# A fourth table looked up exactly in an eight-core recommendation tower

### What does this kernel compute?

```python
e = jnp.stack([tbl_0[ids[:, 0]], ..., tbl_26[ids[:, 26]]], axis=1)   # 27 tables, rows of 128 fp32
interactions = jnp.einsum('bfd,bgd->bfg', e, e).reshape(B, 27 * 27)
z = jnp.concatenate([bottom, interactions[:, TRIL_IDX]], axis=1)     # pairs below the diagonal
h = jnp.concatenate([z, bottom], axis=1)
h = jnp.maximum(h @ W_top1 + b_top1, 0.0)
h = jnp.maximum(h @ W_top2 + b_top2, 0.0)
y = h @ W_top3
```

### What does the change do?

Table 3 joins the tables that are multiplied as they stand. It therefore has no high or low part, and the parts of tables 4 to 12 each move one slot forward among the four part slots. VectorE makes all ten masks of the third group ahead of low part 4, and the later masks and lows stand in a new order; the high parts stand ahead of other copies; the masks and the gathers have new counts; transpose (0, 1) stands between lookups 7 and 8.

```diff
-DIRECT = (0, 1, 2)
+DIRECT = (0, 1, 2, 3)
...
-MASK_AFTER_GATHER = {(0, 4): 1, (1, 0): 2, (1, 4): 3, (2, 0): 4, (2, 2): 5, (2, 4): 6, (2, 9): 9, (3, 6): 12, (4, 0): 14}
+MASK_AFTER_GATHER = {(0, 4): 1, (1, 0): 2, (1, 4): 3, (2, 0): 4, (2, 2): 5, (2, 4): 6, (2, 9): 8, (3, 3): 10, (3, 6): 12, (4, 0): 14}
...
-MASKS_AND_LOWS = [("masks", 0, range(8)), ("masks", 1, range(8)), ("masks", 2, range(5)), ("low", 3),
-        ("masks", 2, range(5, 10)), ("low", 4), ("masks", 3, range(2)), ("low", 5), ("masks", 3, range(2, 7)), ("low", 6),
-        ("masks", 3, range(7, 10)), ("masks", 4, range(1)), ("low", 7), ("masks", 4, range(1, 2)), ("low", 8),
-        ("masks", 4, range(2, 5)), ("low", 9), ("masks", 4, range(5, 8)),
+MASKS_AND_LOWS = [("masks", 0, range(8)), ("masks", 1, range(8)), ("masks", 2, range(10)), ("low", 4), ("masks", 3, range(4)), ("low", 5), ("masks", 3, range(4, 6)), ("low", 6),
+        ("masks", 3, range(6, 10)), ("low", 7), ("masks", 4, range(2)), ("low", 8), ("masks", 4, range(2, 5)), ("low", 9),
+        ("masks", 4, range(5, 8)),
         ("low", 10), ("low", 11), ("low", 12)]
 
-HIGHS_BEFORE = {1: (3,), 2: (4, 5), 3: (6,), 4: (7,), 5: (8,), 7: (9, 10, 11), 9: (12,)}
-
-
-GATHER_AFTER = {6: ("mask", 1, 7), 7: ("mask", 2, 1), 8: ("low", 3), 9: ("mask", 2, 5), 10: ("mask", 2, 7),
-        11: ("low", 4), 12: ("low", 5), 13: ("mask", 3, 4), 14: ("low", 6), 15: ("mask", 3, 8),
-        16: ("low", 7), 17: ("low", 8), 18: ("mask", 4, 3), 19: ("low", 9), 20: ("mask", 4, 6),
-        21: ("mask", 4, 7), 22: ("low", 10), 23: ("low", 11), 24: ("lookup", 10), 25: ("lookup", 11), 26: ("lookup", 11),
+HIGHS_BEFORE = {3: (4,), 4: (5, 6), 5: (7,), 6: (8,), 7: (9,), 8: (10,), 9: (11,), 10: (12,)}
+
+
+GATHER_AFTER = {6: ("mask", 1, 7), 7: ("mask", 2, 1), 8: ("mask", 2, 5), 9: ("mask", 2, 8), 10: ("low", 4),
+        11: ("mask", 3, 2), 12: ("low", 5), 13: ("low", 6), 14: ("mask", 3, 8), 15: ("low", 7),
+        16: ("mask", 4, 0), 17: ("low", 8), 18: ("mask", 4, 3), 19: ("low", 9), 20: ("mask", 4, 6),
+        21: ("low", 10), 22: ("low", 11), 23: ("low", 12), 24: ("lookup", 10), 25: ("lookup", 11), 26: ("lookup", 11),
         27: ("lookup", 12)}
...
-        ... ("transpose", 0, 0), ("lookup", 7), ("lookup", 8), ("transpose", 0, 1), ("transpose", 0, 2),
+        ... ("transpose", 0, 0), ("lookup", 7), ("transpose", 0, 1), ("lookup", 8), ("transpose", 0, 2),
```

More of the change, by code:

```diff
@@ L130 @@
 WORK = [("spread", 0), ("spread", 1), ("spread", 2), ("spread", 3), ("spread", 4), ("spread", 5), ("spread", 6), ("lookup", 0), ("lookup", 1),
-        ("lookup", 2), ("lookup", 3), ("lookup", 4), ("lookup", 5), ("lookup", 6), ("transpose", 0, 0), ("lookup", 7), ("lookup", 8), ("transpose", 0, 1), ("transpose", 0, 2),
+        ("lookup", 2), ("lookup", 3), ("lookup", 4), ("lookup", 5), ("lookup", 6), ("transpose", 0, 0), ("lookup", 7), ("transpose", 0, 1), ("lookup", 8), ("transpose", 0, 2),
         ("lookup", 9), ("transpose", 0, 3), ("lookup", 10), ("lookup", 11), ("transpose", 0, 4), ("lookup", 12),
```

### What did one profiled run look like?

One profiled execution on the slowest core, in us unless ns is written; L12 is line 12 of the kernel. 1 busy time (PEld: TensorE's weight loads), 2 busy tenths in 40 slices (PEclk: granted clock), 3 DMA queues, 4 the chain that ended last, 5 costly groups with the idle time before them and its releaser, 6 DMA issues.

```text
span 71.2 us, 1615 instructions; the slowest of 8 cores (68.6 to 71.2 us)
## 1 busy us (share of the span) xinstructions
PE 62.4 (88%) x637; PEld 58.2 (82%) x637; DVE 46.5 (65%) x86; ACT 37.3 (52%) x63; POOL 40.3 (57%) x58
## 2 busy tenths in 40 slices
PE   4999999999549959599998999996989939999990
PEld 4998888889449949499996999784779929999970
DVE  3489999889799998999999700340874833211130
ACT  1589030446676478796599324950897820222220
POOL 3389999908852928567688999997008325000000
PEclk9999999999999999999999999999999999999999
DMA  0989999999999999878989359511102204000000
GB/s 3 171 131 262 297 284 290 304 324 332 293 279 267 261 322 297 322 170 223 292 256 317 121 137 281 77 46 37 37 0 54 52 18 106 9 9 0 0 0 1
DMA packets 5547, 11.90 MB, mean 167 GB/s; under 512 B 1654, under 2 KB 2630, under 8 KB 5539
## 3 DMA queue, kind: packets, MB, share of 16 engines
q1 hardware_dynamic: 4315, 9.73, 48.3%
q0 software_dynamic: 1120, 1.98, 11.7%
q10 hardware_dynamic: 104, 0.08, 0.4%
HBM read 11.40 MB, written 0.00 MB: 160 GB/s over the span
## 4 chain that ended last, share of the span: by engine, by line
PE 63%; DMA 12%; ACT 8%; SPq 5%; issue 5%; another core or an unknown queue 3%; DVE 0%
PE col_bank L652 15%; PE col_bank L649 12%; PE mlp_bank L649 10%; DMA stage<-in_hot_tables 10%; PE gram_bank L698 5%; SPq L427 5%; PE mlp_bank L686 4%; ACT pairs L481 4%; ACT eT L471 4%; PE col_bank L718 3%; PE col_bank L686 3%; DMA stage<-pairs 3%; PE gram_bank L673 2%; PE gram_bank L624 2%
## 5 line engine op out<-in xcount | busy, mean ns | idle before, releaser
L382 POOL DMA_INDIRECT rows<-in_tbl,idx x28 | 31.2, 1114 | 12.2 <-DVE parts L559 7.5
L552 DVE TENSOR_SCALAR mask<-pairs,rowid 128x512 fp32r<-128x512 f32 (+2 forms) x44 | 22.4, 565 | 1.3 <-issue 0.8
L466 ACT ACTIVATE parts<-stage 128x1024 fp32r<-128x1024 f32 (+1 forms) x10 | 11.6, 1171 | 8.1 <-DMA stage<-in_hot_tables 7.5
L649 PE MATMUL mlp_bank<-mask,parts 128*128 128x256 f32 x92 | 12.1, 287 | 2.8 <-DVE parts L559 1.7
L649 PEld LDWEIGHTS mlp_bank<-mask,parts 128*128 128x128 f32 x92 | 11.3, 191 | 3.5 <-DVE parts L559 1.9
L559 DVE TENSOR_TENSOR parts<-stage,parts 128x1024 fp32r<-128x1024 f32 (+1 forms) x10 | 13.3, 1347 | 0.5 <-issue 0.5
L649 PE MATMUL col_bank<-mask,parts 128*128 128x256 f32 x88 | 11.6, 286 | 0.7 <-ACT eT L471 0.7
L471 ACT ACTIVATE eT<-col_bank 128x256 f32<-128x256 f32 (+1 forms) x13 | 8.7, 720 | 6.1 <-PE col_bank L649 3.1
L649 PEld LDWEIGHTS col_bank<-mask,parts 128*128 128x128 f32 x88 | 10.9, 191 | 0.9 <-ACT eT L471 0.9
L652 PE MATMUL col_bank<-mask,stage 128*128 128x256 f32 x48 | 11.0, 391 | 0.0
L652 PEld LDWEIGHTS col_bank<-mask,stage 128*128 128x128 f32 x48 | 9.4, 198 | 1.4
(11 more groups left out here) (56 smaller groups left out, 55.6 us busy)
## 6 DMA issues: line engine op xcount, KB each, us to landing
stage<-in_hot_tables SPq DMA_DIRECT2D x7, 512.0 KB
stage<-in_hot_tables SPq DMA_DIRECT2D x5, 640.0 KB
stage<-in_hot_tables SPq DMA_DIRECT2D x2, 256.0 KB, 4.6
w<-in_w_pairs SPq DMA_DIRECT2D x2, 256.0 KB
stage<-in_w SPq DMA_DIRECT2D x1, 512.0 KB
rows<-in_tbl,idx POOLq DMA_INDIRECT x28
w<-in_w_bottom_a SPq DMA_DIRECT2D x1, 256.0 KB
stage<-in_w_bottom_b SPq DMA_DIRECT2D x1, 256.0 KB
```

The source lines that it names most:

```text
L382: pool.indirect_dma_start(out=rows_of(h, f), out_offset=None, in_=tables[GATHERED_TABLES[f]], in_offset=bass.IndirectOffsetOnAxis(ap=idx[: ...
L466: nc.scalar.activation(part_of(k, 0), stage_of(k), ACT.Copy).then_inc(high_made, 1)
L552: nc.vector.tensor_scalar(mask_of(n, c), ids_of(ks), row_of(ks[0], c), None, ALU.is_equal).then_inc(masks_made[n], 1)
L649: last = nc.tensor.matmul(out, part_of(k, part)[:, c * D:(c + 1) * D], one_hot, start=(c == 0 and part == 0), stop=(last_chunk and part == ...
```

### What were the times without the change?

| | before |
|---|---|
| time, median of 3 runs (range) | 72.92 us (72.29 to 73.5) |
| the profiled execution: time / span of its slowest core | 73.04 us / 71.2 us |
| spans of the 8 cores | 68.6 to 71.2 us |
| TensorE matmul busy | 62.4 us (88%) |
| VectorE busy | 46.5 us (65%) |
| ScalarE busy | 37.3 us (52%) |
| GpSimd busy | 40.3 us (57%) |
| HBM read | 11.40 MB, 160 GB/s over the span |
| chain that ended last | TensorE 63%, DMA 12%, ScalarE 8% |

### What was predicted before the run?

VectorE, not TensorE, was taken to pace the lookup stage. One gap closed, equal work put into it and a few tenths won in smaller gaps gave 72.6 us, range 71.6 to 73.8.

### Did it help?

The edit cost 1.9% of the run time.

| | before | after |
|---|---|---|
| time, median of 10 runs (range) | 72.83 us (72.29 to 73.5) | 74.45 us (73.56 to 75.75) |
| ratio to before | 1 | 1.0191, 95% interval 1.0123 to 1.0259 |
| the profiled execution: time / span of its slowest core | 73.04 / 71.2 us | 74.7 / 72.9 us |
| the eight spans | 68.6 to 71.2 us | 69.3 to 72.9 us |

A forecast was written before the change was run, and what follows sets the result against it.

The forecast's parts named there:

- The exact lookup costs 1.4 us more of TensorE and fills an old wait: Table 3's lookup on TensorE: 3.68 us instead of 2.26, from 16.9 to 20.6 us, filling the wait for low part 4.
- The VectorE time saved is not kept, low part 4 starts at about 18.8 us because high part 4 waits for a copy: ScalarE's copy of lookup 2 ends at 16.9 us, then high part 4 takes 1.3; low part 4 had started at 18.99.
- High part 5 comes late as well, 0.5 us idle: High part 5 waits for the copy of lookup 3, ends near 22.5 us; VectorE is ready at about 22.0 us.
- From there VectorE has the same work as before, less a 0.3 us gap, so low part 10 starts near 37.1 us: VectorE after the 0.5 us idle: tenth low part near 37.1 us instead of 36.98, tenth lookup near 38.3.
- without a break: VectorE in the lookup stage before the change: said to make the masks and low parts with no waits, setting the pace.
- Behind it TensorE and the late gathers keep their times: After the tenth lookup, near 38.3 us: TensorE and the late gathers were to keep their times.
- The way to slower: high parts queued behind copies come late more than once and add 1.5 us on VectorE, 74.5 us: ScalarE's high parts, behind its copies and table 8's load, delay VectorE; slower by over 2% had chance 0.15.
- The load of table 8: Load that must wait for lookup 3 (20.6 us); high parts queued behind it were part of the 74.5 us slower way.

### Why was the prediction wrong?

The forecast was 72.6 us, little change. Measured were 74.45 us, 1.0191 of before, outside the range of 71.6 to 73.8 us.

The main cause is the new order of ScalarE's early high parts. High part 4 now stands behind the copy of lookup 2, and high parts 5 to 8 behind later copies than before; VectorE therefore stood 1.60 us before low part 4. With high parts 4 to 8 alone put back to their old places, all the rest of the change kept, the kernel took 0.995 of before (0.9889 to 1.001): the loss is gone. The forecast had this wait in its sum and took it to cost nothing, as low part 4 would come no later than before; but it used up the lead that VectorE needed for the waits behind it: with high parts 4 to 8 back low part 10 came at 36.18 us on average instead of 37.38, though the wait for gather 14 was still there (1.02 us). By which path the order costs the whole 1.9% is shown only in part.

Point by point:

- *The exact lookup costs 1.4 us more of TensorE and fills an old wait.* Right: 3.62 us for 3.68 forecast, and table 4 began at 20.01 us instead of 20.53. The exact lookup alone, with the other orders of the kernel before, took 72.74 us against 73.17, too few runs for an interval but no sign of a loss.
- *The VectorE time saved is not kept, low part 4 starts at about 18.8 us because high part 4 waits for a copy.* Right: 18.46 us (before 18.99), and 18.27 on average over the cores.
- *High part 5 comes late as well, 0.5 us idle.* Wrong, but small: high part 5 was ready when VectorE came to low part 5. The wait near it, 0.27 us, stands before the mask ahead of it, which waits for gather 10.
- *From there VectorE has the same work as before, less a 0.3 us gap, so low part 10 starts near 37.1 us.* This is the step that failed: it put new waits at nothing. The first mask of the fifth group waits for gather 14, which the new list releases from a mask instead of low part 6; it ran beside low part 7, took 2.23 us instead of 1.04, and VectorE stood 1.03 us. The gap was not 0.3 us less but 0.7 us more. Low part 10 came at 37.65 us on the slowest core, 37.38 on average for 36.95 before. Nor did VectorE run "without a break" before: it had stood 0.51, 0.49 and 0.32 us. With both waits taken away (all high parts in their old places, and the mask waiting for gather 13) the kernel took 0.9922 of before (0.9853 to 0.9992).
- *Behind it TensorE and the late gathers keep their times.* Failed for the gathers. Gathers 21 to 23 now wait for low parts 10, 11 and 12; gather 23 stood 1.22 us for low part 12 on the slowest core, and the last gather started 1.0 us later on average (49.41 for 48.39). On the four cores with the slowest one the pair products began 0.86 us later, but from there to the end they took 25.62 us for 25.64: the stretch to the last transpose was 0.39 us longer (7.15 for 6.76), what follows 0.41 us shorter. So the longer span of these cores, 0.85 us, lies ahead of the pair products. The slowest core (5, where it was 4 before) lost more: ScalarE stood 2.65 us before the copy of lookup 9, high part 12 behind it came late, lookup 12 began at 43.84 us for 42.34, the pair products at 46.79 for 45.30, and the span was 1.7 us longer. The forecast had no such stop; but with high part 12 put ahead of that copy again, TensorE did not wait there and the kernel still took 1.0176 of before (1.0045 to 1.0308), so the stop is not shown to be the loss.
- *The way to slower: high parts queued behind copies come late more than once and add 1.5 us on VectorE, 74.5 us.* Its cause is borne out by the run with high parts 4 to 8 put back, and it had a chance of only 0.15. Its path is not: up to low part 10 VectorE waited for a high part once, and low part 10 came 0.43 us later on average, not 1.5. That 74.5 lies beside the measured 74.45 is partly luck. The load of table 8, which it also named, shows no wait.

One way was not considered at all: a core that falls behind meets other work. Removing the wait for gather 14 alone brought the pair products 1.0 us forward on average but the time only to 1.0133 of before (1.0032 to 1.0234); moving high part 12 forward as well gave 1.0181 (1.0075 to 1.0288). In both, ScalarE stood for 1.65 to 2.30 us on the slowest core before copies whose lookups were done, and TensorE stuttered in the pair products on the cores of one die, as it also did before the change.

The two waits cost VectorE about the same but the time does not treat them alike. Releasing the mask by gather 13 takes 0.6% off with the high parts late (1.0191 to 1.0133) and with them early (0.9981 to 0.9922); putting the high parts back takes 2.1% off either way (1.0191 to 0.9981, 1.0133 to 0.9922). Yet each edit brings the pair products 1.0 to 1.2 us forward on average. (The intervals, 0.5 to 1.1% each way, are about as wide as the smaller effect.) The traces show a part of the difference: on the four cores of the slower die the pair products began at 45.09 and 45.11 us in the two kernels with the high parts late and gather 13, near the 45.02 us of before, but from there to the end they took 25.84 and 26.14 us for 25.64; with high parts 4 to 8 back they began at 44.64 us and took 25.76. Why is open, as is what releases ScalarE's stops, and these are single traces.

On the shared ports the Trainium skill bears: "SBUF — State Buffer", section "SBUF: two separate sides", says that VectorE and GpSimd share a port pair as an exclusive lock, and that of a VectorE instruction with two SBUF inputs and a GpSimd instruction that reads SBUF the one that starts first has it for the whole instruction. The trace agrees as far as it goes: low part 7 reads two SBUF tensors, and gather 14, started 0.07 to 0.12 us behind its start, took 2.19 to 2.23 us on all eight cores; released behind low part 6 in the kernel before it took 1.04 us. A gather that starts first keeps its time: gather 20 in the kernel before began 0.13 us ahead of low part 10 on the slowest core and took 1.02 us, 1.02 to 1.06 us on all eight.

### What carries over to other kernels?

When one stage leaves an engine's list, look at what its place in the list had released and held: here the rounding of high part 4 lost its early slot to a copy that waits for a whole lookup, and a gather came to start inside a low part, where it took 2.23 us instead of 1.04. Put the step that feeds the busiest engine ahead of a copy that nobody waits for yet. Count the waits of that engine before and after, not its busy time alone: VectorE's work fell by 1.2 us and its waits rose by 1.6 us.

### What did the runs show of the hardware that was not expected?

- Pacing the gathers pays for itself. With the six pauses in the changed kernel shortened from 384 to 176 columns it took 76.33 us against 73.55 us for the kernel before. That is 1.038 of before for the 1.019 of the change alone, so by an estimate from these two ratios the shorter pauses cost about 1.4 us, though the last gather started sooner (48.96 for 49.41 us on average); there is no interval, and in all seven runs two to four cores of one die ran at a mean granted clock of 0.954 to 0.977. Lengthened to 592 columns in the kernel before they cost nothing (0.9972 of before, 0.9923 to 1.0021).
- The four cores of one die stutter in the pair products and those of the other hardly: TensorE issues a few matmuls and then stands some 0.4 us, several times over. With short pauses the stretch from the first pair product to the last transpose took 8.72 us against 5.51 us (means of four cores); a part of the 8.72 us is a lower granted clock on two cores. Which die it is differs between the traces. The Trainium skill, "Runtime: NRT & Kernel Launch", section "Instruction fetch mechanics", says that engines refill their instructions in blocks of 16 KiB through a DMA queue of their own, mostly hidden. The rows agree on the size, five packets and 0.08 MB on one instruction queue; no run here shows that the stutter comes from it.
- On the cores of the die that doesn't stutter the last gather and the end keep a nearly fixed distance: 2.5 to 2.8 us to the last transpose on all but two cores of these traces, and 17.6 to 18.3 us from there to the end where the granted clock stayed full. The slowest core is mostly one that stutters, but not always: with high part 12 alone put back, and with the longer pauses in the kernel before, it was a core that did not. There TensorE waited 1.73 and 1.30 us for gathered rows, its granted clock then fell to a mean of 0.62 and 0.60 between 54 and 58 us, so for most of that stretch to 1.2 GHz instead of 2.4, and 128 pair products took 5.21 and 5.13 us instead of 3.62.
